# Attention stacks for keys and queries through DRAM planes instead of selection matmuls

## What was changed

- The selection matmuls, their PSUM banks and both copies are gone. The high and low parts of k and q lie side by side in one tile `split`. Per unit (a chunk of 128 channels of a batch, that is two steps), SyncE's queue writes them to a DRAM plane (`send_terms`) and reads them back as 48-row blocks (`stack_terms`); the stacks are a ring of three units (6 steps). The order of channels that this needs is put in the weights on the host.
- The constant rows (1, and -1 twice) come from a DRAM tensor, once per attention; the mask row comes by DMA with each unit. The query scores read 49 rows, the key scores 51, of 64 before.
- k and q are projected earlier (`fill`), and ScalarE's copies and roundings are moved with them.
- The reciprocal of the softmax sums is split in a high and a low part by VectorE; each spreading matmul in fp32 becomes two in fp32r.
- The mask is turned to floats earlier. `sel` has 1536 columns instead of 3072.

In bytes, one unit writes 128 rows x 3 terms x 768 floats (1.15 MB) in attention 0 and x 512 floats (0.77 MB) in attention 1, and reads as much.

```diff
+            def send_terms(at, n):
+                b, c = divmod(n, CH)
+                NK, w = keys(at), width(at)
+                for ready in (s.khi_ready, s.klo_ready, s.qhi_ready, s.qlo_ready):
+                    sp.wait_ge(ready, turn(at, b, c))
+                signal, _ = sent_all(at, n)
+                out = planes[at][n]
+                sp.dma_start(out[0:2].rearrange("a p x -> p a x"), split[:, c, :, 0:w].bitcast(F32)).then_inc(signal, 16)
+                sp.dma_start(out[2, :, 0:NK], k_part(at, c, 0).bitcast(F32)).then_inc(signal, 16)
+                sp.dma_start(out[2, :, NK:w], q_part(at, c, 0).bitcast(F32)).then_inc(signal, 16)
+
+            def stack_terms(at, n):
+                slot = UNIT_STEPS * (n % RING_UNITS)
+                sp.wait_ge(*sent_all(at, n))
+                if n >= RING_UNITS:
+                    sp.wait_ge(s.keyscores_ready, unit(at, UNIT_STEPS * (n - RING_UNITS + 1), 0))
+                signal, _ = stacked_all(at, n)
+                for e in range(2):
+                    out = stack_rows(at)[64 * e:64 * e + TERM_ROWS, slot:slot + UNIT_STEPS]
+                    sp.dma_start(out.rearrange("p s t x -> p (s t x)").bitcast(F32),
+                                 planes[at][n, :, 64 * e:64 * e + 64].rearrange("a (d q) x -> d a (q x)", q=4))\
+                      .then_inc(signal, 16)
...
+                out = stack_rows(at)[TERM_ROWS:P:64, slot:slot + UNIT_STEPS].rearrange("p s t x -> p (s t) x")
+                sp.dma_start(out[:, :, 0:SEQ].bitcast(F32), mask_floats[...]).then_inc(signal, 16)
...
                 for k in range(ATT_STEPS):
                     wait_read(sp, at, "m", k)
                     for e in range(2):
...
+                        sp.dma_start(query_rows(at)[row:row + 2, k % SLOTS, :, :].bitcast(F32),
+                                     mrow[4 * e:4 * e + 4, k % 2, :]).then_inc(shift[k % 2], 16)
+                    n = k // UNIT_STEPS + 2
+                    if n < STACK_UNITS:
+                        if k % UNIT_STEPS == 0:
+                            send_terms(at, n)
+                        else:
+                            stack_terms(at, n)
...
-                    def key_stack(_, t):
...
-                    def query_stack(_):
...
-                    if 1 <= k <= ATT_STEPS:
-                        for t in range(PAIRS - at):
-                            emptied("ks", k - 1, t)
-                        emptied("qs", k - 1)
+                    if 1 <= k <= ATT_STEPS and (k - 1) % UNIT_STEPS == 0:
+                        pe.wait_ge(*stacked_all(at, (k - 1) // UNIT_STEPS))
...
-                            last = mm(PS[...], K("sum_pick", og), rden[:, :], start=True, stop=True)
+                            mm(out, R("sum_pick", og), rhigh[:, :], start=True, stop=False)
+                            last = mm(out, R("sum_pick", og), rlow[:, :], start=False, stop=True)
```

More of the change, by code:

```diff
@@ L54 @@
 YSQ_STEP, YMS_STEP, YROOT_STEP, YRS_STEP, M1_STEP = 14, 15, 16, 17, 18
-SLOTS = 4
+SLOTS = 6
+UNIT_STEPS = 2
+STACK_UNITS = CH * BATCH
+RING_UNITS = SLOTS // UNIT_STEPS
+TERMS = 3
+TERM_ROWS = TERMS * HD
 PV_AT = ((1, 3), (1,))
@@ L64 @@
 VROW = HEADS * VW + 32 - VW
+STACK_ORDER = np.concatenate([c * P + np.array([(2 * q + e) * HD + x for e in range(2) for x in range(HD) for q in range(4)])
+                              for c in range(CH)])
 MASKED = float(2.0 ** 100)
@@ L163, in build @@
             rst = sb("rst", [P, HALVES, HT], stack=st)
+            xm = sb("xm", [P, MIX, CH, HT], stack=st)
+            vv = sb("vv", [P, PLANES, HT], stack=st)
+            gg = sb("gg", [P, PLANES, HT], stack=st)
         with ExitStack() as st:
@@ L168, in build @@
             qfull = sb("qfull", [P, CH, SEQ], stack=st)
[L169 to L173, removed]
+            split = sb("split", [P, CH, 2, HT + SEQ], F32R, stack=st)
+            stacks = sb("stacks", [P, SLOTS * PAIRS * (HT + SEQ)], F32R, stack=st)
+            O = sb("O", [P, 2, GROUPS, SEQ], stack=st)
+            rden = sb("rden", [P, SEQ], stack=st)
+            rhigh = sb("rhigh", [P, SEQ], F32R, stack=st)
+            rlow = sb("rlow", [P, SEQ], F32R, stack=st)
+            mx = sb("mx", [P, 2, 2, GROUP], stack=st)
+            mxs = sb("mxs", [P, 2, 2, 2, 2, PAIRS], F32R, stack=st)
             probs = sb("probs", [P, 2, 2, PAIRS, 2, 2, SEQ], stack=st)
             probs_end = nc.sbuf_base
[L176 to L179, removed]
+            hid_full = sb("hid_full", [P, 2, HT], stack=st)
             Y = sb("Y", [P, PLANES, HT], stack=st)
@@ L203, in build @@
         w_low = over("w_low", [P, 2, MCOLS], wa_end, 2 * MCOLS)
-        y_high, y_low = (khi, klo), over("y_low", [P, PLANES, HT], Y_end, PLANES * HT)
+        mrow = mask_rows[0:2 * GROUP, 0:2 * SEQ].bitcast(F32).rearrange("p (i q) -> p i q", i=2)
+        y_high = [split[:, hf].rearrange("p a x -> p (a x)")[:, 0:CH * HT].rearrange("p (c t) -> p c t", c=CH)
+                  for hf in range(HALVES)]
+        y_low = over("y_low", [P, PLANES, HT], Y_end, PLANES * HT)
         hid_parts = over("hid_parts", [P, 2, MT, HT], probs_end, 2 * MT * HT)
         hid_high, hid_low = hid_parts[:, 0], hid_parts[:, 1]
-        hid_full = aug[:, :].rearrange("p b t -> p (b t)").rearrange("p (m t) -> p m t", m=2)
         ctx_square = vp[:, :].rearrange("p b k x -> p (b k x)")[:, 0:PLANES * HT].rearrange("p (n t) -> p n t", t=HT)
@@ L233, in build @@
         shift = [s.shift0, s.shift1]
+        sent, stacked = [s.sent0, s.sent1], [s.stacked0, s.stacked1]
+        planes = [nc.dram_tensor(f"planes{at}", (STACK_UNITS, TERMS, P, (HT, SEQ)[at] + SEQ), F32, kind="Internal").ap()
+                  for at in range(2)]
+        fixed = [nc.dram_tensor(f"fixed{at}", (3, SLOTS * PAIRS * ((HT, SEQ)[at] + SEQ)), F32, kind="Internal").ap()
+                 for at in range(2)]
         def half(t, hf):
@@ L309, in fill @@
             inside, old = 0 <= k < ATT_STEPS, b - 2
-            more, own, late = inside and b + 1 < BATCH, inside and b > 0, inside and b not in early_v(at)
+            more, late = inside and b + 1 < BATCH, inside and b not in early_v(at)
             if k == STEPS - 1:
@@ L313, in fill @@
             if at == 0:
-                rows = {(0, 0): (old >= 0, [("sum", old)]), (0, 1): (own, [("k", b, 1, 0)]), (0, 2): (own, [("k", b, 1, 1)]),
-                        (0, 3): (old >= 0, [("den", old, 0), ("den", old, 1)]),
-                        (1, 0): (own, [("q", b, 1)]), (1, 1): (old >= 0, [("o", old, 0, 0)]),
+                rows = {(0, 0): (old >= 0, [("sum", old)]), (0, 1): (more, [("k", b + 1, 0, 0)]),
+                        (0, 2): (more, [("k", b + 1, 0, 1)]), (0, 3): (old >= 0, [("den", old, 0), ("den", old, 1)]),
+                        (1, 0): (more, [("q", b + 1, 0)]), (1, 1): (old >= 0, [("o", old, 0, 0)]),
                         (1, 2): (old >= 0, [("o", old, 0, 1)]), (1, 3): (old >= 0, [("o", old, 1, 0)]),
-                        (2, 0): (old >= 0, [("o", old, 1, 1)]), (2, 1): (more, [("k", b + 1, 0, 0)]),
-                        (2, 2): (more, [("k", b + 1, 0, 1)]), (2, 3): (more, [("q", b + 1, 0)]),
-                        (3, 0): (late, [("v", b, 0, 0)]), (3, 1): (late, [("v", b, 0, 1)]),
+                        (2, 0): (old >= 0, [("o", old, 1, 1)]), (2, 1): (more, [("k", b + 1, 1, 0)]),
+                        (2, 2): (more, [("k", b + 1, 1, 1)]), (2, 3): (late, [("v", b, 0, 0)]),
+                        (3, 0): (late, [("v", b, 0, 1)]), (3, 1): (more, [("q", b + 1, 1)]),
                         (3, 2): (late, [("v", b, 1, 0)]), (3, 3): (late, [("v", b, 1, 1)])}
@@ L323, in fill @@
             if i == 0:
[L324 to L328, removed]
+                return [("q", b + 1, g)] if more and g < 2 else []
+            rows = {0: [(old >= 0, ("sum", old)), (more, ("k", b + 1, 0, 0))],
+                    1: [(old >= 0, ("den", old, 0)), (old >= 0, ("den", old, 1)), (more, ("k", b + 1, 1, 0))],
+                    2: [(old >= 0, ("o", old, 0, 0)), (old >= 0, ("o", old, 0, 1))],
+                    3: [(old >= 0, ("o", old, 1, 0)), (old >= 0, ("o", old, 1, 1))]}
             return [piece for due, piece in rows[g] if due]
@@ L374, in turn, with width, stack_rows, key_rows @@
             return CH * (BATCH * at + b) + c + 1
+        def width(at):
+            return keys(at) + SEQ
+        def stack_rows(at):
+            return stacks[:, 0:SLOTS * PAIRS * width(at)].rearrange("p (s t x) -> p s t x", s=SLOTS, t=PAIRS)
+        def key_rows(at):
+            return stack_rows(at)[:, :, :, 0:keys(at)]
+        def query_rows(at):
+            return stack_rows(at)[:, :, :, keys(at):width(at)]
+        def k_part(at, c, part):
+            return split[:, c, part, 0:keys(at)]
+        def q_part(at, c, part):
+            return split[:, c, 1 - part, keys(at):width(at)]
+        def sent_all(at, n):
+            return sent[n % 2], 16 * 3 * (STACK_UNITS // 2 * at + n // 2 + 1)
+        def stacked_all(at, n):
```

(126 more changed lines are left out.)

87 lines of the change are left out of this document (23 added, 64 removed).

## What the kernel has to compute

```python
# attention 0: queries from latents (256), keys and values from 256 context + 256 latent tokens
q = (latents @ q_w + q_b).reshape(b, k_len, NH, DH)
kv = (h @ kv_w + kv_b).reshape(b, p + k_len, NH, DH, 2)
attn = jnp.einsum('bkhd,bnhd->bhkn', q, kmat) / DH
attn = jnp.where(full_mask[:, None, None, :], attn, -jnp.inf)
attn = jax.nn.softmax(attn, axis=-1)
attn_out = jnp.einsum('bhkn,bnhd->bkhd', attn, v)
...
# attention 1: 256 queries, 256 keys
scores = jnp.einsum('bhtd,bhsd->bhts', Q, K) * scale
scores = jnp.where(mask, scores, -inf)
attn = jax.nn.softmax(scores, axis=-1)
out = jnp.einsum('bhts,bhsd->bhtd', attn, V)
out = hidden_states + jnp.tanh(gate) * (out @ Wo.T)
```

## The kernel as it stood

| what | value |
|---|---|
| time, median of 3 (lowest, highest) | 762.4 us (761.35, 762.62) |
| the profiled execution's own time | 762.05 us |
| its span in the trace | 760.1 us |
| busy: PE, DVE, ACT, POOL | 87%, 64%, 41%, 28% |
| 240 to 345 us (attention 0): PE, DVE, ACT busy of 105 us | 101.17, 74.45, 65.78 us |
| 640 to 745 us (attention 1): PE, DVE, ACT busy of 105 us | 97.19, 67.64, 67.55 us |
| chain that ended last: PE, DVE, ACT, DMA | 62%, 28%, 5%, 1% |
| row maximum (L1275), mean of 96 | 1221 ns |
| `wr` from DRAM, 1024 KB, issue to landing | 5.0 us |
| DMA traffic over the span | 24 GB/s |

### One profiled run, no edit

How to read it: one execution, slowest core, us unless ns; L and a number is a source line. 1 busy time by engine, 2 the same in 40 slices (tenths; PEclk the granted TensorE clock), 3 DMA queues, 4 the chain that set the end, 5 groups by cost and what they waited for, 6 DMA issues and landing times.

```text
span 760.1 us, 9895 instructions
## 1 busy us (share of the span) xinstructions
PE 660.9 (87%) x3944; PEld 422.4 (56%) x3944; DVE 486.3 (64%) x649; ACT 313.7 (41%) x459; POOL 216.0 (28%) x247
## 2 busy tenths in 40 slices
PE   4898897688977999999889999798977889799986
PEld 2344445466745666666547774344455567667754
DVE  3528879965676776767515356359699765766752
ACT  2231231233416775657544543220421335486651
POOL 1133845331002231221023243216744220121100
PEclk9899998889979999999979999999989799999999
DMA  9600000000010000000000013000000000000000
GB/s 340 273 1 0 1 0 1 1 1 1 1 63 2 2 3 3 2 1 2 2 1 1 1 56 125 1 0 1 0 1 0 1 1 1 0 4 3 16 17 28
DMA packets 4693, 18.18 MB, mean 24 GB/s; under 512 B 1188, under 2 KB 2726, under 8 KB 3496
## 3 DMA queue, kind: packets, MB, share of 16 engines
q1 hardware_dynamic: 4648, 17.55, 6.2%
HBM read 16.24 MB, written 1.05 MB: 23 GB/s over the span
## 4 chain that ended last, share of the span: by engine, by line
PE 62%; DVE 28%; ACT 5%; issue 3%; DMA 1%; SPq 0%; POOL 0%; DVEq 0%
PE PS L613 6%; PE PS L468 5%; PE PS L844 5%; PE PS L469 5%; DVE mx L1275 4%; DVE PS L1081 4%; PE PS L858 4%; PE PS L800 3%; PE PS L825 3%; PE PS L530 3%; PE PS L724 2%; PE PS L715 2%; PE PS L877 2%; PE PS L734 2%; DVE xm L1051 2%
## 5 line engine op out<-in xcount | busy, mean ns | idle before, releaser
L1275 DVE TENSOR_REDUCE mx<-PS 128x2 f32<-128x1024 f32 (+1 forms) x96 | 117.2, 1221 | 49.1 <-PE PS L800 35.5
L1565 ACT ACTIVATE probs<-PS 128x1024 f32<-128x1024 f32 x96 | 98.0, 1021 | 59.8 <-PE PS L825 59.6
L1777 POOL CAST mxs<-mx 128x8 fp32r<-128x8 f32 x32 | 6.1, 191 | 202.9 <-DVE mx L1275 202.9
L844 PE MATMUL PS<-probs,vp 128*32 128x256 f32 x768 | 52.9, 395 | 0.0
L587 PE MATMUL PS<-vhi,sel 128*128 128x512 f32 x64 | 38.6, 602 | 16.5 <-DVE xc L1096 4.9
L1707 POOL TENSOR_TENSOR xm<-xm,xaP 128x1024 f32<-128x1024 f32 x20 | 44.3, 2229 | 23.7 <-DVE xm L1051 23.7
L825 PE MATMUL PS<-qst,kst 64*128 64x256 f32 x384 | 41.0, 291 | 9.9 <-ACT probs L1565 8.8
L1081 DVE TENSOR_TENSOR PS<-PS,kS 128x512 f32<-128x512 f32 x64 | 43.6, 687 | 9.4 <-PE PS L590 9.3
L825 PEld LDWEIGHTS PS<-qst,kst 64*128 64x128 f32 x384 | 33.9, 189 | 17.7 <-ACT probs L1565 12.7
L1715 POOL TENSOR_TENSOR sq<-sq,rr 128x512 f32<-128x512 f32 x16 | 20.4, 1277 | 81.1 <-DVE sq L1096 81.1
L468 PE MATMUL PS<-xm,wr 128*128 128x512 f32 x72 | 38.7, 620 | 5.3 <-DVE xm L1051 4.4
(11 more groups left out here) (215 smaller groups left out, 1523.9 us busy)
## 6 DMA issues: line engine op xcount, KB each, us to landing
wa<-in_wa SPq DMA_DIRECT2D x1, 3328.0 KB, 23.9
wr<-in_w SPq DMA_DIRECT2D x3, 1024.0 KB, 5.0
xm<-in_sel SPq DMA_DIRECT2D x1, 1536.0 KB, 10.5
wr<-in_w SPq DMA_DIRECT2D x1, 1280.0 KB, 13.2
wa<-in_wa SPq DMA_DIRECT2D x1, 1280.0 KB, 7.3
wr<-in_w SPq DMA_DIRECT2D x1, 1152.0 KB, 5.2
X<-in_x SPq DMA_DIRECT2D x2, 512.0 KB, 5.4
C<-in_ctx SPq DMA_DIRECT2D x1, 1024.0 KB, 16.8
```

Of the source, the lines that this page charges most:

```text
L844: last = mm(PS[32 * h:32 * h + 32, 4, (G % 2) * SEQ:(G % 2 + 1) * SEQ], vp[:, place, block + kt, head * VW:head * VW + 32], probs[:, G % 2 ...
L1275: v.tensor_reduce(out, got, AX_X, ALU.max).then_inc(s.max_ready, 1)
L1565: a(probs[:, G % 2, kk, t].rearrange("p e i q -> p e (i q)"), PS[:, 0:2, :], ACT.Exp)\
```

## On the chip

Run time went down by 0.83%.

The changed kernel took 755.55 us (median of 6 runs, 753.35 to 757.65) beside 762.14 us before (6 runs, 761.35 to 762.62): ratio 0.9917, 95% interval 0.9897 to 0.9936. It is faster by 6.6 us where 26 were forecast. The profiled executions have spans of 755.2 and 760.1 us, a difference of 4.9 us, and what follows accounts for those. The changed kernel's runs spread over 4.3 us, those of before over 1.3.

What follows compares the result with a forecast made beforehand. TensorE was taken as the bound in both attentions, busy 101 of 105 us in the first. Gains of 31 us, less 5 us for SyncE's queue, gave 736 us, range 724 to 752, with 0.88 for faster by over 0.2%.

Steps and rivals of the forecast that it cites:

- The stacks: Attention 0's steps: selection matmuls making key and query stacks take 1.3 us per step; 1.1 come back for 16 steps, 17 us.
- a floor of 1.8 us per unit: Attention 0: a unit cannot be shorter than its score (0.5 us) and the maximum behind it (1.24 us), about 1.8 us.
- The heads: Before each attention's first score: mask arithmetic and first stacks go, saving some 2.5 us, and about 2 in attention 1.
- Attention 1, about 5 us from moved projections: Attention 1: stacks sit in a unit already at the floor of the maxima; only moved projections help, about 5 us.
- The spreading in fp32r: Spreading denominators in fp32r saves roughly 0.8 us of TensorE, eight times; 5 us net of the split on VectorE.
- 5 us taken off for the queue: SyncE's queue in attention 1: stack traffic under short steps, and the small maxima copy sharing the queues, cost 5 us.
- the forecast's 11: Attention 1: a unit's write and read of 0.77 MB each, plus the wait for landing, need some 11 us.
- attention 0 hides its traffic: Attention 0, with steps of 9 us, should hide its DRAM traffic.

## Review

### Why the prediction was right in direction and wrong in size

**The main cause.** The change made the kernel faster, 762.14 to 755.55 us, because TensorE was the bound in attention 0's steady steps and lost its selection matmuls there: the last twelve of sixteen steps fell from 120.07 to 109.11 us. The gain stayed at a quarter of the forecast for several causes, and runs show two of them. One is the clock. In attention 0's first steps TensorE waited again and again for the maxima and had half clock for some 24 of the 35 us from 215 us on, after 13 before. With filler matmuls on constant data in three of these steps the clock there stayed at 1.00 and the kernel took 751.77 us, 3.8 us less with more work. The other is the split of the reciprocals for the fp32r spreading: 5 us of gain were put on it, and with it undone the kernel took 752.80 us, not longer. Over the whole span 109 us ran at 1.2 GHz after 71 us before, and what the rest of that costs was not isolated: with such fillers in both attentions and attention 1's DRAM trips left out the kernel took 747.30 us (745.38 to 749.77), 8.2 us less, where fillers in attention 0 alone gave 3.8 and the trips alone 2.6. The remaining 1.8 us are within the spread of its runs.

**The stacks cost 1.3 us a step in attention 0, of which 1.1 come back over 16 steps, 17 us.** It was 10.2 us, and this is the step that failed. The stacks are what the selection matmuls made, and the forecast took every duration at full clock and the new idle time only as a floor of 1.8 us per unit, that is, it held that idle time costs only itself. From the 4th to the 16th copy of the maxima 11.0 us came back, 0.9 us a step. In the first steps nothing did: from the first score to the 4th copy it took 38.76 us after 38.00, with scores of 0.8 us for 0.5 and projections of 2.0 us for 1.06. With the fillers, at full clock, the same stretch took 34.64 us, 3.4 us less than before, which is the 1.1 us a step over these three steps. The Trainium skill, "TensorE: Matmul & The Clock Gate", section "What's actually happening", says that "the default state is throttled, and activity releases the throttle"; the trace agrees, with the clock at 0.50 after a stretch of 1.97 us busy in 5, and at 1.00 when fillers made that 4.61.

**The heads, 2.5 and 2 us.** The heads are the stretches from the last x to an attention's first score. Mis-sized: they gave 1.0 and 0.1 us. The mask arithmetic and the first stacks did leave that way, but projections of the next batch (1.99 us in either attention) now stand there. The mask arithmetic moved to an earlier place of the chain (0.61 us at 195.03 and at 625.91). The 2.45 us by which attention 0 starts later were not foreseen; this arithmetic is part of them, and the rest, at the start of the kernel, differs between executions (the first copy of maxima came at 220.54 us in one kernel with the same code up to there and at 222.55 in this one).

**Attention 1, about 5 us from moved projections.** It lost 3.0 us instead, 83.85 to 86.89 from first score to last copy. With the trips of units 2 to 7 left out the kernel took 752.91 us, 2.6 us less, but even then attention 1 gained only 0.6 us on the kernel before over its 16 copies. There too the half clock took its part: it had none before and has 0.50 around 655 and 675 us and 0.66 at 710 to 715 us after. Without the trips, fillers brought its third step from 6.05 to 4.59 us, but two late steps then took 9.10 and 8.05 us, after 7.89 and 5.35, so no gain of attention 1 as a whole is shown.

**The spreading in fp32r, 5 us net.** Not found: with the split undone the kernel took 752.80 us, not shown to differ from 755.55. PE's saving of 0.8 us a batch was sized right and stands against 0.78 us on VectorE, which was on the chain at that point; the forecast had priced that side at 1.4 us for all eight batches.

**5 us taken off for the queue.** Right in kind and twice too large for what the trip alone costs: 2.6 us. From the first write's issue to the landing unit 2 took 11.6 us (651.21 to 662.85), as the forecast's 11, and TensorE waited 0.17 us for it; it waited 2.91 us for unit 3. A 4 KB copy behind bulk took 4.07 us for 1.74 alone. The Trainium skill, "DMA: Bandwidth & Descriptors", section "Queues, rings and completion order", says that the descriptors of SyncE's row are taken in ring order on each of the 16 engines; that copy agrees. That attention 0 hides its traffic was borne out: leaving its trips out too gave 752.67 us, 0.3 us less.

**What stays open.** The terms of the forecast add up to 31.5 us (31 as written), 26.5 with the 5 taken off, and the two profiled executions differ by 4.9, so 21.6 us are missing in them. Attention 0's steps account for 6.8 of these, and the fillers gave 4.1 of them back; the spreading for 5.0; the heads for 3.3; attention 1's steps for 3.0; and stretches that the forecast did not price for 3.4, of which 2.45 are the later start. The steady steps of attention 0 came 2 us short of their 1.1 us each without an experiment of their own; the split is on the chain there. Half clock late in attention 1 persisted even in the fastest kernel (0.88, 0.50 and 0.94 in the three stretches of 10 us from 690, so 13.6 us of it), and was not taken away; the shares of waiting and of contention in attention 1 were not told apart.

### What to carry to other kernels

Work taken off TensorE is worth its duration only where TensorE stays busy. Where the freed time turns into short waits for another engine, the granted clock can fall and the matmuls left there last up to twice as long (here 2.00 us for 1.06, and 0.8 for 0.5), so price such a stretch once at full and once at half clock, and read the clock row of the profile before anything else when a gain is missing. Before moving work to an engine that isn't the bound on average, look where it stands in that engine's order: a reciprocal between two maxima is on the chain even at 61% busy. And read a DMA's row on the chain as its time in flight: what it costs is the idle time of the engine that waits, here 0.17 us of a row of 6.12.

### What the runs showed of the hardware

- Adding 48 matmuls made a kernel 3.8 us faster (ratio 0.9853 against 0.9917, intervals apart), by keeping the granted clock at 1.00.
- The clock fell in attention 0 with no long wait ahead of it: between 216 and 221 us TensorE made scores of 0.5 us with three waits of 1.3 us for a maximum between them, and the next score took 0.8 us.
- A 4 KB copy from SBUF to SBUF took 1.74 us alone and, in the one case on the chain, 4.07 us behind reads of 0.77 MB on the same queue.
